# Reordering the loads, key projections and last softmax of a two-block transformer kernel

**Trace summary.** The page is one execution under the profiler, slowest core; times in us unless marked ns, Lnnn a source line. Parts: engine busy times, 40 slices in busy tenths (PEclk is TensorE's granted clock), DMA queues, the critical chain, the costliest instruction groups (busy, mean ns, idle before and its releaser), DMA issues.

```text
span 153.7 us, 2933 instructions; the slowest of 8 cores (149.4 to 153.7 us)
## 1 busy us (share of the span) xinstructions
PE 137.8 (90%) x1104; PEld 94.7 (62%) x1104; DVE 112.9 (73%) x251; ACT 91.4 (59%) x153; POOL 54.9 (36%) x66
## 2 busy tenths in 40 slices
PE   7899998789679969999999999986988679999994
PEld 7855694667467835666666666554676564545673
DVE  1328868987766899999999999990654469787551
ACT  3558555877028779798898989885004119533340
POOL 5500001100169057677767676766901100000000
PEclk9999999999975899999999999999999998888885
DMA  6899999952379999999500000029910000000000
GB/s 93 156 262 391 339 301 306 376 186 70 117 164 198 183 166 209 237 407 322 226 0 2 4 0 2 4 77 217 226 30 0 0 0 0 0 4 0 2 2 9
DMA packets 4863, 20.33 MB, mean 132 GB/s; under 512 B 832, under 2 KB 1344, under 8 KB 3872
## 3 DMA queue, kind: packets, MB, share of 16 engines
q1 hardware_dynamic: 4848, 20.13, 49.2%
HBM read 18.54 MB, written 1.59 MB: 131 GB/s over the span
## 4 chain that ended last, share of the span: by engine, by line
PE 61%; DVE 13%; DMA 10%; issue 8%; ACT 3%; SPq 2%; POOL 1%; POOLq 0%; DVEq 0%; ACTq 0%
PE ps L1133 18%; PE ps L1152 10%; PE ps L1248 6%; DMA early<-in_mask 6%; PE ps L1114 5%; DVE lg L783 3%; PE ps L998 2%; DMA keys_space<-k_dram 2%; PE ps L1275 2%; PE ps L1268 2%; PE ps L1257 2%; PE ps L1095 2%; DMA k_dram<-saved 2%; PE ps L1283 2%; PE ps L948 2%
## 5 line engine op out<-in xcount | busy, mean ns | idle before, releaser
L360 POOL TENSOR_TENSOR weighted<-pc,g_t 128x512 f32<-128x512 f32 x30 | 37.8, 1284 | 20.4 <-ACT pc L474 20.4
L783 DVE CUSTOM_DVE_ANT_0 lg<-ps,mask 128x2048 f32<-128x2048 f32 x16 | 36.6, 2289 | 4.1 <-PE ps L1114 3.7
L465 ACT ACTIVATE lg<-lg,cols 128x2048 f32<-128x2048 f32 x16 | 32.1, 2004 | 8.5 <-DVE cols L783 8.5
L1133 PE MATMUL ps<-start,lg 128*128 128x128 f32 x256 | 35.4, 284 | 1.2 <-ACT lg L465 0.9
L1133 PEld LDWEIGHTS ps<-start,lg 128*128 128x128 f32 x256 | 28.3, 144 | 13.1 <-issue 7.1
L793 DVE TENSOR_TENSOR weighted<-ps,g_t 128x512 f32<-128x512 f32 x34 | 21.8, 683 | 2.1 <-PE ps L1133 2.0
L948 PE MATMUL ps<-ones 128*128 128x128 f32 x92 | 16.7, 328 | 1.0 <-POOL ones L322 1.0
L1152 PE MATMUL ps<-weighted,v 128*32 128x256 f32 x256 | 16.7, 384 | 0.0
L474 ACT ACTIVATE pc<-ps 128x512 f32<-128x512 f32 x30 | 16.1, 583 | 0.5 <-PE ps L1133 0.5
L948 PEld LDWEIGHTS ps<-ones 128*128 128x128 f32 x92 | 14.8, 239 | 1.8 <-POOL ones L322 1.0
L320 POOL TENSOR_TENSOR rstd<-ve,minus_half 128x1 f32<-128x1 f32 x6 | 3.3, 552 | 34.0 <-DVE ve L571 34.0
(11 more groups left out here) (234 smaller groups left out, 218.2 us busy)
## 6 DMA issues: line engine op xcount, KB each, us to landing
keys_space<-k_dram SPq DMA_DIRECT2D x6, 384.0 KB
early<-in_wu SPq DMA_DIRECT2D x1, 2048.0 KB, 19.1
context<-in_wg SPq DMA_DIRECT2D x1, 2048.0 KB, 25.5
keys_space<-in_bgu SPq DMA_DIRECT2D x2, 1024.0 KB, 10.8
k_dram<-saved SPq DMA_DIRECT2D x6, 256.0 KB, 4.9
context<-in_ctx_t SPq DMA_DIRECT2D x2, 512.0 KB, 8.3
early<-in_mask SPq DMA_DIRECT2D x4, 256.0 KB, 8.8
context<-in_ctx_r SPq DMA_DIRECT2D x2, 512.0 KB, 9.6
```

Of the source, the lines that this page charges most:

```text
L360: pool.tensor_tensor(weights[i // 2 % 2][:, 4 * q:4 * q + 4, i % 2, :], pc[:, n % COPIES, :].rearrange("p (c n) -> p c n", c=4), g_t[:, 4 ...
L465: act.activation(ring[i % 3], ring[i % 3], ACT.Exp, bias=mn[:, i % 3:i % 3 + 1], scale=-1.0, accum_out=den1[:, i:i + 1]).then_inc(s["exp_r ...
L783: dve.tensor_tensor_reduce(ring[i % 3], ps[:, 0:4, :].rearrange("p a n -> p (a n)"), mask1[:, :], 1.0, FAR, ALU.add, ALU.min, mn[:, i % 3: ...
L1133: ins = tp(ps[:, bank, n * 128:(n + 1) * 128], ring[i % 3][:, c * 128:(c + 1) * 128], ident)
```

**Timings so far.**

| | us |
|---|---|
| median of 2 runs | 157.14 (155.84 to 158.44) |
| the profiled execution | 155.52 |
| its span, slowest core | 153.7 (cores: 149.4 to 153.7) |
| PE busy | 137.8 (90%) |
| DVE busy | 112.9 (73%) |
| ACT busy | 91.4 (59%) |
| POOL busy | 54.9 (36%) |

**Task.**

```python
x = x + xattn0(ln(x), ctx, ctx, mask0)           # one head, masked softmax over 2048 keys
x = x + attn0(ln(x))                             # decayed linear attention
x = x + moe(ln(x))                               # top 2 of 8 experts, gelu
x = x + xattn1(ln(x), ctx, ctx, group, mask1)    # 16 heads of 8 columns
x = x + attn1(ln(x))                             # causal softmax over 128 rows
x = x + soft_moe(ln(x))                          # 16 experts x 64 slots
# inside xattn1:
k = split(ctx @ wk + bk); v = split(ctx @ wv + bv)
p = softmax(q @ k.T / sqrt(8) - 1e9 * (1 - mask), -1) * group
out = (p @ v) @ wo + bo
```

**Modification.** Loads: the first half of the context rows is queued ahead of the fourth quarter of the first mask, the second half behind it, both ahead of the rest of `first`. First block: on ScalarE the third quarter's exponentials stand ahead of widening the fourth mask quarter; on TensorE the context products follow each transposed quarter, and the two row sums are made before the scores. Keys: the projection of the second quarter moves behind the first block and that of the fourth behind the read-out; its splitting steps on VectorE and ScalarE move later with it, and products of ones are dropped in several places. The first two groups of keys are fetched tile by tile, the first tile ahead of the last save. The second mask is widened in two halves. Head loop: the second head's scores stand ahead of the last group of queries; the last head's exponentials are made in four quarters, and its transposed quarters alternate with the value products; the quarters 2 and 3 of head 14 go to VectorE instead of the ScalarE copy and GpSimd.

```diff
 QUERY_GROUPS = ((0,), (1, 2, 3), (4, 5, 6, 7), (8, 9, 10, 11), (12, 13, 14, 15))
-QUERY_BANKS = (3, 4, 5, 6, 7)
-
-
-BUSY = {"loads": 9, "folded queries": 1, "first scores": 2, "second quarter": 1, "reading out": 1, "gates' rows": 3, "queries' rows": 3, "query parts": 4, "first exponentials": 3,
+QUERY_BANKS = (3, 4, 5, 7, 6)
+
+
+BUSY = {"loads": 9, "folded queries": 1, "first scores": 1, "reading out": 1, "queries' rows": 3, "query parts": 4, "first exponentials": 2,
         "soft mixture's rows": 5, "normalised heads": 2, "output's rows": 2, "self attention's rows": 4,
...
 BANK = {(i, q): (2, 3, 4, 5)[q] if i == HEADS - 1 else TURN[(4 * i + q) % 3] for i in range(HEADS) for q in range(4)}
-VIA_COPY = tuple((i, q) for i in range(HEADS - 1) for q in (2, 3))
+VIA_COPY = tuple((i, q) for i in range(HEADS - 2) for q in (2, 3))
 ON_VECTOR = tuple((i, q) for i in range(HEADS) for q in range(4) if (i, q) not in VIA_COPY)
...
         mn = cols[:, 72:78]
+        last_den = cols[:, 64:68]
         d_max, d_sum = cols[:, 40:48], cols[:, 56:64]
...
                 for q in (2 * half, 2 * half + 1):
+                    if q == 3:
+                        sp.dma_start(ctx_r[:, 0:8, :], a["ctx_r"][:, 0:8, :]).then_inc(s["ctxr_in0"], 16)
                     at = slice(q * 512, (q + 1) * 512)
                     sp.dma_start(mask0[:, at].bitcast(I32), a["mask0"][:, at]).then_inc(s[f"mask0_in{q}"], 16)
+            sp.dma_start(ctx_r[:, 8:16, :], a["ctx_r"][:, 8:16, :]).then_inc(s["ctxr_in1"], 16)
             sp.dma_start(first[:, FIRST_NOW:], a["first"][:, FIRST_NOW:]).then_inc(s["firstb_in"], 16)
-            sp.dma_start(ctx_r[:, 0:8, :], a["ctx_r"][:, 0:8, :]).then_inc(s["ctxr_in0"], 16)
-            sp.dma_start(ctx_r[:, 8:16, :], a["ctx_r"][:, 8:16, :]).then_inc(s["ctxr_in1"], 16)
             sp.dma_start(second[:, :], a["second"]).then_inc(s["second_in"], 16)
...
             save(0, 2)
+
+            def bring(n, tile):
+                first_head, end = KEY_GROUPS[n]
+                heads, row = slice(first_head, end), TILE * tile
+                sp.dma_start(keys[row + DH:row + ROWS, heads, :],
+                             k_dram[tile, 0:2, :, heads].rearrange("p d h t -> (p d) h t").unsqueeze(1)
+                             .to_broadcast([REPEATED, PARTS, end - first_head, HALF])).then_inc(s[f"keys_in{n}"], 16)
+                sp.dma_start(keys[row:row + DH, heads, :], k_dram[tile, 2, :, heads]).then_inc(s[f"keys_in{n}"], 16)
+
+            sp.wait_ge(s["k_saved"], 16 * 5)
+            bring(0, 0)
+            bring(1, 0)
             sp.wait_ge(s["k_low"], 4)
...
             sp.wait_ge(s["k_saved"], 16 * 2 * PARTS)
-            for n, (first_head, end) in enumerate(KEY_GROUPS):
-                heads = slice(first_head, end)
+            bring(0, 1)
+            bring(1, 1)
+            for n in range(2, len(KEY_GROUPS)):
                 for tile in range(2):
-                    row = TILE * tile
-                    sp.dma_start(keys[row + DH:row + ROWS, heads, :],
-                                 k_dram[tile, 0:2, :, heads].rearrange("p d h t -> (p d) h t").unsqueeze(1)
-                                 .to_broadcast([REPEATED, PARTS, end - first_head, HALF]))\
-                      .then_inc(s[f"keys_in{n}"], 16)
-                    sp.dma_start(keys[row:row + DH, heads, :], k_dram[tile, 2, :, heads]).then_inc(s[f"keys_in{n}"], 16)
+                    bring(n, tile)
...
             widen_mask(2)
+            exponentials0(2)
             widen_mask(3)
-            exponentials0(2)
             exponentials0(3)
...
             act.activation(factors, bases, ACT.Exp, bias=bases[:, 3:4], scale=-1.0).then_inc(s["s0_factors"], 1)
+            act.wait_ge(s["pt0_psum"], 4)
+            act.activation(p0_t[:, 1536:2048], ps[:, 3, :], ACT.Copy).then_inc(s["pt0_late"], 1)
             act.wait_ge(s["fold_psum"], 3)
             act.activation(folds[:, 129:385], ps[:, 7, 129:385], ACT.Copy).then_inc(s["fold_ready"], 1)
-            act.wait_ge(s["pt0_psum"], 4)
-            act.activation(p0_t[:, 1536:2048], ps[:, 3, :], ACT.Copy).then_inc(s["pt0_late"], 1)
             quarter_part("middle", 0)
-            quarter_part("high", 1)
             act.wait_ge(s["second_in"], 16)
...
             act.activation(write_read[:, :], ps[:, 7, 0:128], ACT.Copy).then_inc(s["rw_ready"], 1)
+            quarter_part("high", 1)
             quarter_part("high", 2)
-            quarter_part("middle", 1)
-            quarter_part("high", 3)
             act.wait_ge(s["v0_psum"], 1)
             act.activation(t0[:, :], ps[:, 3, 0:N], ACT.Copy).then_inc(s["v0_ready"], 1)
+            quarter_part("middle", 1)
             quarter_part("middle", 2)
+            quarter_part("high", 3)
             quarter_part("middle", 3)
             copy_values(0)
-            act.wait_ge(s["mask1_in"], 16)
-            act.activation(mask1[:, :], mask1[:, :].bitcast(I32), ACT.Identity, bias=masked, scale=-MASKED)\
-               .then_inc(s["mask1_ready"], 1)
+
+            def widen_second(half):
+                row = mask1[:, half * HALF:(half + 1) * HALF]
+                act.wait_ge(s["mask1_in"], 16)
+                act.activation(row, row.bitcast(I32), ACT.Identity, bias=masked, scale=-MASKED).then_inc(s["mask1_ready"], 1)
+
+            widen_second(0)
             act.wait_ge(s["logits_max"], 1)
...
             copy_values(3)
+            widen_second(1)
...
                                scale=-1.0, accum_out=den1[:, i:i + 1]).then_inc(s["exp_ready"], 1)
+
+            def last_exponentials(q):
+                if q == 0:
+                    act.wait_ge(s["scores_masked"], HEADS)
+                i, at = HEADS - 1, slice(q * 512, (q + 1) * 512)
+                act.activation(ring[i % 3][:, at], ring[i % 3][:, at], ACT.Exp, bias=mn[:, i % 3:i % 3 + 1],
+                               scale=-1.0, accum_out=last_den[:, q:q + 1]).then_inc(s["exp_ready"], 1)
...
-            for n in range(4):
+            for n in range(3):
                 copy_queries(n)
             exponentials(0)
-            copy_queries(4)
+            copy_queries(3)
             for i in range(HEADS):
-                heads_done = i % 2 == 0 and i >= 4
-                if heads_done and i < HEADS - 2:
+                if i % 2 == 0 and i >= 4:
                     copy_heads(i // 2 - 2)
-                if i + 1 < HEADS:
+                if i + 1 < HEADS - 1:
                     exponentials(i + 1)
-                if heads_done and i == HEADS - 2:
-                    copy_heads(i // 2 - 2)
+                elif i + 1 < HEADS:
+                    for q in range(4):
+                        last_exponentials(q)
+                if i == 0:
+                    copy_queries(4)
                 for q in range(4):
...
             mask_scores0(2)
+            left_over(0)
             mask_scores0(3)
...
             dve.tensor_scalar(bases, m0, rowc, None, ALU.add).then_inc(s["s0_bases"], 1)
-            left_over(0)
-            dve.wait_ge(s["firstb_in"], 16)
-            link(dve.tensor_tensor(xb[:, :], x[0], w["bo_rows"], ALU.add))
             copy_p0(2)
             copy_o0(0)
+            copy_o0(1)
             dve.wait_ge(s["s0_factors"], 1)
...
             step(dve.tensor_scalar(factors, factors, rinv0, None, ALU.mult))
-            copy_o0(1)
+            copy_o0(2)
+            dve.wait_ge(s["firstb_in"], 16)
+            link(dve.tensor_tensor(xb[:, :], x[0], w["bo_rows"], ALU.add))
             dve.wait_ge(s["fold_ready"], 3)
...
-            copy_o0(2)
             add_quarter(0)
...
-            normalise(x[1], 1, lambda: left_over(1))
+            normalise(x[1], 1)
             zero_future()
             keep_transpose(1)
-            left_over(2)
+            left_over(1)
...
             step(dve.tensor_tensor(xb[:, :], x[1], xn[:, :], ALU.add))
-            left_over(3)
+            left_over(2)
             dve.wait_ge(s["ro_psum"], 1)
...
             normalise(x[2], 2, lambda: embedding_statistics(0, 1, 2))
+            left_over(3)
+            keep_transpose(2)
             low_part(0)
-            keep_transpose(2)
-            low_part(1)
             l, shifted, ex, rank, wts = (router[:, i, :] for i in range(5))
...
             dve.tensor_scalar(shifted, l, top, None, ALU.subtract).then_inc(s["logits_max"], 1)
-            low_part(2)
+            low_part(1)
...
+            low_part(2)
+            dve.wait_ge(s["ht_psum"], 2)
+            dve.tensor_copy(hid_t[:, 2:4, :].rearrange("p k n -> p (k n)"), ps[:, 7, 0:256]).then_inc(s["ht_ready"], 1)
             low_part(3)
...
             step(dve.reciprocal(pair, pair))
-            embedding_statistics(3)
-            dve.wait_ge(s["ht_psum"], 2)
-            dve.tensor_copy(hid_t[:, 2:4, :].rearrange("p k n -> p (k n)"), ps[:, 7, 0:256]).then_inc(s["ht_ready"], 1)
             dve.wait_ge(s["f0_psum"], 1)
...
```

(74 more changed lines are left out.)

**Estimate beforehand.** TensorE and VectorE were taken as both full in the head loop, alternating at an unchanged pace, so only the front and tail could move: +0.2 - 1.8 = -1.6 us, giving 155.5 us, range 152.9 to 158.0.

**Effect.** Run time went up by 1.2%.

| | before | changed |
|---|---|---|
| median | 156.2 us (10 runs) | 158.45 us (11 runs) |
| ratio | | 1.012 (95% interval 1.007 to 1.017) |
| the profiled execution | 155.52 us | 158.74 us |
| its span, slowest core | 153.7 us | 157.0 us (cores: 152.3 to 157.0) |
| PE busy | 137.8 us | 139.4 us |

The changed kernel is slower by about 1.9 us. The ratios and their intervals leave disturbed runs out, while the medians hold all runs, so where a ratio differs from that of two medians, the ratio is the one to read. The page of the changed kernel shows where the granted TensorE clock was low; the line of before stands in its profile.

What follows compares the result with a forecast made beforehand.

Steps and rivals of the forecast that it cites:

- Its front: Everything ahead of the head loop's steady pace: +0.2 us in the sum, the loop starting within 0.3 us of before.
- Behind it lie the save and the fetch, which now has two issues ahead of it instead of four, 1.2 us less.: Behind the last low part of the keys: fewer issues ahead of the fetch save 1.2 us; keys land about 0.7 us later.
- The second scores, which no longer wait behind late queries, win that back.: Start of the head loop: second scores ahead of late queries win back the about 0.7 us by which keys land later.
- The last low part of the keys 1.8 us later, and the router's exponential 0.95 us later: Ahead of the loop: router's exponential starts near 33.2 instead of 32.25 us; last low part ends about 1.8 us later, near 37.5.
- The first block 0.2 us earlier at best: First block: fourth quarter's exponentials end near 19.2 instead of 18.0 us, context products fill the gap; at best 0.2 us earlier.
- The tail 1.6 us, and 0.2 us for the reciprocal: End of head loop: quarters and earlier copy fill TensorE's hole, 1.6 us; reciprocal moved ahead, 0.2 us; together -1.8 us.
- The way to the other side: Start of loop: fewer products of ones, later keys: TensorE longer at half clock, keys slip 2 us more; 158.5 us.

**Why the prediction was wrong.**

The prediction said 155.5 us, a gain of 1.6 us (range 152.9 to 158.0). Measured were 158.45 us against 156.2 us, ratio 1.012 (1.007 to 1.017). Its tail, the end of the head loop, was right. Its front was not: the sum put 0.2 us of loss on everything ahead of the loop's steady pace, and the traces have 3.3 us.

**Main cause.** From the third mask step of the first block to the third head's mask step (VectorE adding the mask to that head's scores) the median core took 41.12 instead of 37.78 us, so the head loop reaches its pace 3.3 us later, and the tail gives back only 1.68 us. Ahead of the pace three things cost time. The last low part, the last piece of the keys that the save waits for, is ready 1.72 us later after the first block (13.33 instead of 11.61 us). Fetching the first two groups of keys one tile at a time, which should have paid for that, is cancelled because its early issues hold the last save. And the first transposed quarters stand behind the late queries.

The second and the third were put back. With one group of keys instead of two fetched ahead of the last save, the first scores came 1.55 us sooner behind the last low part, and the ratio to before was 0.996 (0.987 to 1.006), on another chip than the 1.012. With that and the old start order of the loop, the ratio was 1.002 (0.988 to 1.015) where the changed kernel had 1.020 (1.010 to 1.029) on the same chip, 2.8 us less. The clearest comparison has the first block's loads and masks in the old order in both kernels, on one chip: there these two edits took the ratio from 1.016 (1.011 to 1.022) to 1.005 (1.002 to 1.008), 1.7 us less. So the two together are shown to cost time; what each costs alone is read from the stretches.

**"Behind it lie the save and the fetch, which now has two issues ahead of it instead of four, 1.2 us less." This step failed.** Said of the fetch that brings the first keys, the count of issues behind the save was right: from the first of them to the first scores it took 4.0 instead of 5.4 us on the median core. The four issues in front of the save were left out: SyncE issues in order, and it starts the early fetches only when the last save but one has landed, at 37.0 us in the slowest core. The four took until 39.7 us, while the last low part was ready at 38.58 us. The last save waited 1.0 to 1.4 us on 7 of the 8 cores and 0.8 us on the other. From the last low part to the first scores the changed kernel took 8.23 us, the kernel before 8.29 us; with one group fetched early and no hold it took 6.68 us. So the fetch by tile is worth 1.6 us, a little more than the 1.2 us predicted, and the hold, with a save that took about 0.15 us longer, took all of it. The fetch of the last saved bytes has to wait for the save in any order of issues. The page "DMA: Bandwidth & Descriptors" of the Trainium skill (section "Two DMAs through the same engine are not ordered") says that the ordering a kernel author has is the completion semaphore. The trace agrees as far as it can: the program waits for that semaphore, and the fetch is issued 3.1 us behind the last save. No run here leaves the wait out. The same page (section "Issuing engines are not separate DMA queues") calls the sequencer's time to start a DMA usually small beside the DMA. For one issue the trace agrees: 0.48 to 0.95 us, beside 3.08 us of a save from issue to landing. Four in a row took 2.7 us, and that is not small.

**"The second scores, which no longer wait behind late queries, win that back." This step failed.** This is the step that puts the second head's scores ahead of the last group of queries. They do start sooner: from the first to the second head's mask step it takes 3.52 instead of 3.79 us. More was not to be had, as TensorE then waits 0.37 us for VectorE's first mask step on every core. But the last query group is only moved behind them, into the path of the first transposed quarters, whose exponentials are ready before TensorE is: 52.26 against 53.74 us in the slowest core. From the second mask step to the first transposed quarter it takes 2.29 instead of 1.33 us, and to the third head's mask step 9.57 in all instead of 8.18 us. With the new start order added to the kernel that had only the new tail, the stretch from the first to the third head's mask step grew by 0.8 us (9.15 instead of 8.36 us); the time grew by 2.15 us, of which the traces show only these 0.8 us as the edit's. With the start order put back alone in the changed kernel, the stretch fell to 8.06 us, and the ratio was 1.006 (0.995 to 1.016). These rows are TensorE's in the timeline of the kernel before: second scores, products of ones, transposed quarters.

```profile
47.43 1.04 PE L1114 MATMUL ps<-keys_space,queries 56*128 56x512 bf16 x4
...
48.40 1.65 PE L948 MATMUL ps<-ones 128*128 128x128 f32 x6
...
49.84 2.25 PE L1133 MATMUL ps<-start,lg 128*128 128x128 f32 x12
```

And these are the same in the changed kernel, with the late queries between:

```profile
50.37 1.03 PE L1139 MATMUL ps<-keys_space,queries 56*128 56x512 bf16 x4 [0.37 <-DVE cols L809]
...
51.34 1.46 PE L1120 MATMUL ps<-q_split,spread 32*128 32x128 bf16 x12
...
52.73 1.22 PE L975 MATMUL ps<-ones 128*128 128x128 f32 x4
...
53.74 2.77 PE L1160 MATMUL ps<-start,lg 128*128 128x128 f32 x12
```

All of this runs at half clock (1.2 GHz): the 12 transposes that take 2.77 us here take 1.53 us in the body of the loop. The granted clock by stretches of 2 us, in the kernel before and in the changed kernel:

```profile
46.00:48.00 2.00, 2.00 (x23) 1.36 (x20) 0.97 (x2) 1.76 (x3) 2.00 (x2) 0.50 0.91 201
48.00:50.00 2.00, 2.00 (x11) 1.60 (x8) 1.49 (x1) 1.77 (x3) 1.80 (x1) 0.50 1.12 188
...
52.00:54.00 2.00, 2.00 (x18) 1.41 (x17) 1.78 (x2) 1.91 (x4) 0.44 (x1) 1.00 1.10 197
```

```profile
48.00:50.00 2.00, 2.00 (x23) 1.74 (x21) 2.00 (x1) 0.60 (x1) 2.00 (x2) 0.50 1.07 184
...
52.00:54.00 2.00, 2.00 (x14) 1.80 (x12) 1.75 (x2) 1.06 (x4) 0.00 (x0) 0.50 1.08 209
54.00:56.00 2.00, 2.00 (x11) 2.00 (x10) 0.93 (x2) 2.00 (x3) 0.00 (x0) 0.50 1.12 193
...
58.00:60.00 2.00, 1.53 (x14) 1.15 (x14) 2.00 (x3) 0.84 (x2) 1.84 (x2) 1.00 1.00 184
```

Columns: stretch, its length, busy time (and instructions) of PE, PEld, DVE, ACT and POOL, granted clock, DMA share, GB/s. Before, the clock fell after TensorE had been busy for 0.96 us of the 2 us from 42 us, and was at full (2.4 GHz) again by 52 us. In the changed kernel TensorE was busy for 0.73 us of the 2 us from 44 us and 1.19 us of the next, as the keys came later; the clock was at half until after 56 us. Over all cores it stayed at half here for about 3 to 10 us before and 10 to 14 us in the changed kernel. The first head's scores alone took 0.97 instead of 0.60 us. No run separates this cost from that of the orders that brought it about. The Trainium skill says on the page "TensorE: Matmul & The Clock Gate" (Part 1) that the clock goes to half when TensorE idles and comes back when it has been busy; the trace agrees in direction: half after the wait for the keys (2.07 us in the changed kernel, 0.93 us before), full again once the loop ran.

**The last low part of the keys 1.8 us later, and the router's exponential 0.95 us later: right.** The low part is 1.72 us later after the end of the first block. Of this, 0.78 us stand in the router: its exponential starts 9.02 instead of 8.24 us after the first block, behind half a mask that takes 1.14 us. The other 0.94 us come behind the router: between its two products on VectorE and the last low part there now stand the third quarter's low part (0.6 us) and the copy of the hidden rows (0.3 us), in the timeline of the slowest core. None of these was put back alone, so the split of the 1.72 us is read from the traces only.

**The first block 0.2 us earlier at best: missed by little.** It ends 0.37 us later against its own third mask step (8.84 instead of 8.47 us). The fourth quarter's exponentials start 1.3 us later behind that step in the slowest core, near the 1.2 us predicted. With the old order of loads and masks in the changed kernel the block ended no earlier on the median core (9.00 us), because TensorE's products then waited for context rows on six cores, and the time stayed at ratio 1.016. So putting this part back does not win the loss back.

**The tail 1.6 us, and 0.2 us for the reciprocal: right.** From the last mask step to the last value product it took 9.57 instead of 11.25 us in every kernel that had the new tail. From there to VectorE's last operation it took 37.05 instead of 37.20 us on the cores at full clock throughout, which fits the earlier reciprocal. The kernel before with nothing but the new tail took 153.08 against 156.05 us on one chip, and on another 154.1 against 154.25 us with ratio 0.994 (0.990 to 0.998).

**The way to the other side was named and priced too low.** The prediction gave 158.5 us for later keys and a TensorE longer at half clock, and 0.08 for slower by over 2%. The keys did land later and the clock did stay at half for longer. From the third mask step of block 1 to the first scores the changed kernel took 2.0 us more (0.37 + 1.72 - 0.06) where the prediction counted at most 0.7 us, so the keys slipped by 1.3 us more than counted, not by 2. Most of that slip came from the order of SyncE's issues, which the diff shows and the prediction does not name, and the loss in the start order is not in this way at all. That 158.5 us is so near the measured 158.45 us is in part luck: it counts from 157.1 us for the kernel before, which measured 156.2 us beside the changed one.

What stays open: with one group fetched early and the start order, the loads and the masks put back, the kernel was still 1.1% slower than with the tail alone (1.005 against 0.994 on one chip). The later key split and TensorE's new order in the first block are what is left, and neither was put back alone.

**What to carry to other kernels.**

A transfer that is started early costs its issue time in the queue that issues it, and everything behind it in program order pays: before putting issues ahead of a critical store, compare when the queue gets free with when the store's data are ready. Moving work from in front of one waiter puts it in front of the next; look at which of the two is on the path, here the transposed quarters and not the second scores. A load moved forward is bound to the order that uses it: putting the old loads back under the new order of products made those products wait. And where several loosely coupled parts are changed together, cut the traces at the same events: a part that gains exactly its 1.68 us can hide behind three others that lose.

**What the runs showed of the hardware.**

The body of the head loop, from the third to the last mask step, took 47.59 us on the median core of every kernel, however late it began. The issue of one fetch of keys took SyncE 0.48 to 0.95 us on the slowest core of the changed kernel. With the new tail, the stretch from the last value product to VectorE's last operation took 37.05 us on the cores that kept full clock there and 38.7 us or more on most of those where it was at half for a part of it, in the same run of the same kernel; that 1.7 us is as large as the whole gain of the tail, and it may be why the tail alone came out at 0.6% in one comparison and at 2.1% in another, which no run shows. In the profiles of the kernel before and of the changed kernel the granted clock was 0.81 on four of the eight cores for 21 to 25 us near their end, and there the same stretch took 40.0 to 40.6 us; in the nine other profiles no core had it.
